# Reordering a fused cross-attention, local-attention and expert kernel: small products between scores and weighing, rows normalised a batch ahead, a new first tile, and wider weight pieces

**Profiler page.** How to read it: one execution, slowest core, us unless ns; L and a number is a source line. 1 busy time by engine, 2 the same in 40 slices (tenths; PEclk the granted TensorE clock), 3 DMA queues, 4 the chain that set the end, 5 groups by cost and what they waited for, 6 DMA issues and landing times.

```text
span 791.0 us, 26602 instructions
## 1 busy us (share of the span) xinstructions
PE 716.1 (91%) x9191; PEld 608.5 (77%) x9192; DVE 474.5 (60%) x1389; ACT 453.0 (57%) x1070; POOL 433.4 (55%) x566
## 2 busy tenths in 40 slices
PE   4799999999999999999999674999999999997995
PEld 3688788888888888888888573787888788875874
DVE  1455666676667666766677638998952990288000
ACT  2556566666666666666666205656657557563752
POOL 6356555555555555555554411577576776674543
PEclk9899999999999999999999996999999999999998
DMA  5322222322332233333322801229124422271000
GB/s 168 88 80 75 75 74 86 86 73 73 86 86 73 73 86 86 72 74 86 86 73 88 320 28 50 80 85 324 41 94 156 135 100 85 85 243 32 20 7 1
DMA packets 55007, 73.85 MB, mean 93 GB/s; under 512 B 5839, under 2 KB 40688, under 8 KB 54962
## 3 DMA queue, kind: packets, MB, share of 16 engines
q1 hardware_dynamic: 49716, 60.96, 25.8%
q0 software_dynamic: 2944, 8.13, 3.4%
q10 hardware_dynamic: 2304, 4.20, 1.4%
HBM read 66.91 MB, written 7.27 MB: 94 GB/s over the span
## 4 chain that ended last, share of the span: by engine, by line
PE 67%; DVE 10%; issue 10%; POOL 4%; DMA 3%; ACT 3%; SPq 1%; POOLq 1%; DVEq 0%; ACTq 0%
PE ps_s L1459 14%; PE ps_kv L1181 8%; PE ps_p L1220 5%; PE ps_kv L1173 5%; PE ps_o L1206 4%; PE ps_s L1192 4%; PE ps_p L1411 3%; PE ps_o L1479 3%; PE ps_kv L1411 3%; DVE w L1158 3%; DVE w L1155 3%; PE ps_m L1316 2%; PE ps_m L1312 2%; PE ps_m L1270 2%; PE ps_s L1443 2%
## 5 line engine op out<-in xcount | busy, mean ns | idle before, releaser
L725 ACT ACTIVATE prob<-prob,neg_max 128x257 f32<-128x257 f32 x256 | 112.8, 501 | 68.6 <-DVE neg_max L912 68.5
L912 DVE CUSTOM_DVE_ANT_0 prob<-ps_s,mask_add 128x257 f32<-128x257 f32 x256 | 95.5, 420 | 50.7 <-PE ps_s L1192 50.5
L1155 DVE CAST w<-w_raw 128x512 fp32r<-128x512 f32 (+1 forms) x108 | 68.2, 632 | 66.8 <-DMA w_raw<-in_L_ffn_W_dram 60.4
L1158 DVE TENSOR_TENSOR w<-w_raw,w 128x512 fp32r<-128x512 f32 (+1 forms) x128 | 102.8, 803 | 5.1 <-DVE w L1158 0.9
L1459 PE MATMUL ps_s<-w,h_hi 128*128 x368 | 93.9, 406 | 12.5 <-DVEq L1161 7.0
L568 POOL TENSOR_TENSOR ctx_parts<-ctx_raw,ctx_parts 128x512 fp32r<-128x512 f32 x64 | 82.3, 1286 | 37.6 <-ACT ctx_parts L720 37.4
L1173 PE MATMUL ps_kv<-ctx_parts,wkv_hi 128*128 128x256 f32 x512 | 86.7, 297 | 10.3 <-DVE wkv_hi L1025 10.3
L1459 PEld LDWEIGHTS ps_s<-w,h_hi 128*128 128x128 f32 x368 | 68.6, 190 | 32.4 <-issue 17.8
L1181 PE MATMUL ps_kv<-wkv_hi,ctx_parts 128*128 128x256 f32 x512 | 87.1, 299 | 2.7 <-ACT kT L729 0.3
L1220 PE MATMUL ps_p<-ident,prob 128*128 128x128 f32 x512 | 80.1, 277 | 0.9 <-DVE probT L934 0.8
L1173 PEld LDWEIGHTS ps_kv<-ctx_parts,wkv_hi 128*128 128x128 f32 x512 | 71.4, 191 | 11.7 <-issue 10.3
(11 more groups left out here) (198 smaller groups left out, 1523.9 us busy)
## 6 DMA issues: line engine op xcount, KB each, us to landing
w_raw<-in_L_ffn_W_dram SPq DMA_DIRECT2D x24, 1024.0 KB, 7.9
ctx_raw<-in_ctx_turned_dram SPq DMA_DIRECT2D x64, 256.0 KB, 3.4
mask_add<-mask_dram SPq DMA_DIRECT2D x64, 128.5 KB, 3.3
rows_dram<-x3n ACTq DMA_DIRECT2D x16, 256.0 KB, 3.7
w_raw<-in_L_ffn_W_dram SPq DMA_DIRECT2D x8, 512.0 KB
xt<-in_x_dram SPq DMA_DIRECT2D x16, 128.0 KB, 2.6
xr<-in_x_dram SPq DMA_DIRECT2D x16, 128.0 KB, 2.3
slot_x<-rows_dram,slot_ids POOLq DMA_INDIRECT x23, 3.7
```

Of the source, the lines that this page charges most:

```text
L725: a.activation(prob[:, g, :], prob[:, g, :], ACT.Exp, bias=neg_max[:, g:g + 1], scale=-1.0).then_inc(exp_done, 1)
L912: d.tensor_tensor_reduce(prob[:, r, :], ps_s[r][:, 0:J], mask_add[:, k, :], -(HD ** -0.5), 3.0e38, ALU.add, ALU.min, neg_max[:, r:r + 1]). ...
L1155: d.tensor_copy(w[:, b, HI, part], raw[:, b, part]).then_inc(rounded, 1)
L1158: d.tensor_tensor(w[:, b, LO, part], raw[:, b, part], f32(w[:, b, HI, part]), ALU.subtract).then_inc(rounded, 1)
```

**Timings so far.**

| | before |
|---|---|
| time, median of 3 runs | 791.76 us (791.49 to 793.59) |
| profiled execution, own time | 792.73 us, span 791.0 us |
| PE busy | 716.1 us, 91% of the span |
| DVE busy | 474.5 us, 60% |
| ACT busy | 453.0 us, 57% |
| POOL busy | 433.4 us, 55% |
| chain that ended last | PE 67%, DVE 10%, issue 10%, POOL 4%, DMA 3%, ACT 3% |

**Computes.**

```python
# x (64, 32, 256), ctx (64, 257, 192), all float32
x = x + xattn(layernorm(x), ctx)      # 16 heads of 16; k = ctx @ Wk, v = ctx @ Wv, q = x @ Wq; softmax over 257; @ Wo
x = x + local_attn(layernorm(x))      # window of 5 neighbours in the 32 rows of a batch entry, weights 256 x 256
x = x + ffn(layernorm(x))             # argmax router over 8 experts; one expert for each of the 2048 rows:
                                      # gelu(x @ W1 + b1), 256->1024; gelu(h @ W2 + b2), 1024->512; h @ W3 + b3, 512->256
```

**Patch.** In the loop, TensorE puts a small product between the scores and the weighing in every step, where before the weighing followed the scores and the small product came later. The queries of the next tile come in step 0 ahead of the values, not in step 1. The rows of a tile are normalised at the end of step 3, one step earlier than before, and no longer between the masking of the third and of the fourth group of scores. The turning of the third normalisation's rows moves behind the local attention's query-key product. In the opening the loads are issued from two queues in another order (keys' weights ahead of values' weights, mask early, second tile's rows early), the key and value weights are rounded and split apart from each other, the rows are turned and the queries made ahead of the keys, and idle TensorE turns the identity to fill time. The low parts of the expert weights are no longer waited for within a matrix piece, W3 is split in pieces of 512 columns instead of 256, and 34 instead of 20 filler transposes follow the routing.

```diff
@@ sync engine (SP): opening loads @@
-            sp.dma_start(last_ctxT[:, :, :], last_turned.rearrange("(c p) b -> p c b", p=P)).then_inc(last_in, 16)
-            load_ctx(0, 0)
-            for i, w in enumerate((Wk, Wv)):
-                sp.dma_start(wkv[:, i, 0, :], w[0:P, :]).then_inc(kv_in, 16)
-                sp.dma_start(wkv[0:C2, i, 1, :], w[P:C, :]).then_inc(kv_in, 16)
-                sp.dma_start(wkv[C2:P, i, 1, :], w[P:C, :]).then_inc(kv_in, 16)
-            sp.dma_start(wq[:, :, :], Wq.rearrange("(c p) n -> p c n", p=P)).then_inc(wq_in, 16)
-            sp.dma_start(mask_bytes[:, :], mask).then_inc(mask_bytes_in, 16)
-            for b in range(1, BT):
-                load_ctx(0, b)
+            sp.dma_start(wkv[:, 0, 0, :], Wk[0:P, :]).then_inc(k_in, 16)
+            sp.dma_start(wkv[0:C2, 0, 1, :], Wk[P:C, :]).then_inc(k_in, 16)
+            sp.dma_start(wkv[C2:P, 0, 1, :], Wk[P:C, :]).then_inc(k_in, 16)
             sp.wait_ge(mask_done, 1)
             sp.dma_start(mask_dram, mask_rows[:, :]).then_inc(mask_stored, 16)
+            sp.dma_start(wkv[:, 1, 0, :], Wv[0:P, :]).then_inc(v_in, 16)
+            sp.dma_start(wkv[0:C2, 1, 1, :], Wv[P:C, :]).then_inc(v_in, 16)
+            sp.dma_start(wkv[C2:P, 1, 1, :], Wv[P:C, :]).then_inc(v_in, 16)
+            load_ctx(0, 1)
+            sp.wait_ge(mask_stored, 16)
+            load_mask(0, 0)
+            sp.wait_ge(xn1_done, 1)
+            load_x(xt, 1, x_in)
+            load_ctx(0, 2)
+            for b in range(1, BT):
+                load_mask(0, b)
+            load_ctx(0, 3)
             for dst, w in ((wo, Wo), (wr, Wr)):
                 sp.dma_start(dst[:, :, :], w.rearrange("(c p) n -> p c n", p=P)).then_inc(w_in, 16)
-            sp.wait_ge(mask_stored, 16)
-            for b in range(BT):
-                load_mask(0, b)
...
@@ GpSimd (POOL): opening @@
                     scale_of(0, 0)
                     shift_ctx(0, 0)
                     split_ctx(0, 0)
-
-                    pool.wait_ge(mask_bytes_in, 16)
-                    g.tensor_scalar(mask_rows[:, :], mask_bytes[:, :], 1.0, -MASKED, ALU.subtract, ALU.mult).then_inc(mask_done, 1)
+                    pool.wait_ge(m_emptied, turn(T, 1) + 1)
+                    place_queries(0)
                     shift_ctx(0, 1)
+                    scale_of(0, 1)
                     split_ctx(0, 1)
+                    for b in range(1, BT):
+                        place_queries(b)
                     shift_ctx(0, 2)
+                    return
...
+                    if k == 3 and next_rows(T):
+                        scale_of(0, T + 2)
...
@@ ScalarE (ACT): opening @@
+                    act.dma_start(mask_bytes[:, :], mask).then_inc(mask_bytes_in, 16)
+                    act.dma_start(last_ctxT[:, :, :], last_turned.rearrange("(c p) b -> p c b", p=P)).then_inc(last_in, 16)
+                    act.dma_start(ctx_raw[:, 0, :, :], ctx_turned[0].rearrange("(c p) j -> p c j", p=P)).then_inc(ctx_in[0], 16)
+                    act.wait_ge(consts, 1)
+                    a.activation(row_inv[:, 0:1], neg_half[:, :], ACT.Exp, bias=neg_half[:, 0:1])
+                    act.dma_start(wq[:, :, :], Wq.rearrange("(c p) n -> p c n", p=P)).then_inc(wq_in, 16)
+                    act.wait_ge(k_in, 16 * 3)
+                    a.copy(wkv_hi[:, 0, :, :], wkv[:, 0, :, :]).then_inc(wk_rounded, 1)
                     round_ctx(0, 0)
-                    act.wait_ge(kv_in, 16 * 6)
-                    a.copy(wkv_hi[:, :, :, :], wkv[:, :, :, :]).then_inc(wkv_split, 1)
+                    copy_q(T)
+                    act.wait_ge(v_in, 16 * 3)
+                    a.copy(wkv_hi[:, 1, :, :], wkv[:, 1, :, :]).then_inc(wv_rounded, 1)
+                    copy_k(0)
                     round_ctx(0, 1)
-                    copy_k(0)
                     copy_v(0, 0)
+                    return
...
@@ VectorE (DVE): order of an iteration @@
+                    dve.wait_ge(mask_bytes_in, 16)
+                    d.tensor_scalar(mask_rows[:, :], mask_bytes[:, :], 1.0, -MASKED, ALU.subtract, ALU.mult).then_inc(mask_done, 1)
                     normalise(0, 0, xt[:, :], xn1[:, :], xn1_done)
+                    dve.wait_ge(wk_rounded, 1)
+                    split_first_rows(0, wk_split)
                     middle(T, 0)
-                    last_rows()
+                    split_last_rows(0, wk_split)
+                    dve.wait_ge(wv_rounded, 1)
+                    split_first_rows(1, wv_split)
+                    split_last_rows(1, wv_split)
                     return
                 for k in range(BT):
                     n = BT * T + k
-                    if k == 0 and has_q:
-                        dve.wait_ge(x_in, 16 * (T + 2))
-                        moments_of(0, T + 1, xt[:, :])
-                    if k == 2 and has_local:
-                        normalise(2, T - 2, x3n[:, 0:D], x3n[:, D:2 * D], xn3_done)
+                    opening = isinstance(T, int) and T == 0 and k == 0
+                    if opening:
+                        dve.wait_ge(x_in, 32)
+                        moments_of(0, 1, xt[:, :])
                     if k == 1 and has_local:
                         dve.wait_ge(lexp_done, T - 1)
                         d.reciprocal(lrow_inv[:, :], lrow_sum[:, :]).then_inc(linv_done, 1)
+                    at = 3 if opening else 2
                     if in_tiles(T):
-                        mask_scores(T, n, k, range(3))
+                        mask_scores(T, n, k, range(at))
                     if k == 2:
                         middle(T, k)
-                    if k == 0 and has_q:
-                        normalise(0, T + 1, xt[:, :], xn1[:, :], xn1_done)
+                    if opening:
+                        normalise(0, 1, xt[:, :], xn1[:, :], xn1_done)
                     if in_tiles(T):
-                        mask_scores(T, n, k, range(3, 4))
+                        mask_scores(T, n, k, range(at, GROUPS))
+                    if k == 0:
+                        middle(T, k)
+                    if k == 2 and has_local:
+                        normalise(2, T - 2, x3n[:, 0:D], x3n[:, D:2 * D], xn3_done)
                     if k == 1 and has_out:
                         add_input(T)
+                    if isinstance(T, int) and T == 0 and k == 0:
+                        last_rows()
                     if not first and exists(T, k - 1) and not (isinstance(T, int) and BT * T + k > B):
                         finish_batch(T if k else T - 1, (k - 1) % BT)
-                    if k != 2:
+                    if k % 2:
                         middle(T, k)
+                    if k == 3 and next_rows(T):
+                        dve.wait_ge(x_in, 16 * (T + 3))
+                        moments_of(0, T + 2, xt[:, :])
                     if in_tiles(T):
                         copy_probT(n)
                     end(T, k)
+                    if k == 3 and next_rows(T):
+                        normalise(0, T + 2, xt[:, :], xn1[:, :], xn1_done)
...
@@ VectorE: splitting the expert weights @@
-                    quarter = (columns.stop - columns.start) // 4
-                    for at in range(columns.start, columns.stop, quarter):
-                        part = slice(at, at + quarter)
+                    for at in range(columns.start, columns.stop, 512):
+                        part = slice(at, at + 512)
                         if not early:
                             d.tensor_copy(w[:, b, HI, part], raw[:, b, part]).then_inc(rounded, 1)
                             k += 1
                             dve.wait_ge(rounded, k)
-                        d.tensor_tensor(w[:, b, LO, part], raw[:, b, part], f32(w[:, b, HI, part]), ALU.subtract).then_inc(rounded, 1)
-                        k += 1
-                        dve.wait_ge(rounded, k)
-                    dve.sem_inc(ready, 1)
+                        last = d.tensor_tensor(w[:, b, LO, part], raw[:, b, part], f32(w[:, b, HI, part]), ALU.subtract)
+                        if at + 512 == columns.stop:
+                            last.then_inc(ready, 1)
+                        elif early:
+                            last.then_inc(rounded, 1)
+                            k += 1
+                            dve.wait_ge(rounded, k)
...
@@ TensorE (PE): small products @@
+            def turn_next_rows(T):
+                _, _, has_local = parts(T)
+                my_turn(T, 0)
+                if isinstance(T, int) and T == 1:
+                    pe.wait_ge(fused_copied, 4)
+                pe.wait_ge(xn1_done, T + 2)
+                for c in range(2):
+                    last = t.transpose(ps_m[:, c * P:(c + 1) * P], xn1[:, c * P:(c + 1) * P], ident[:, :])
+                if not has_local:
+                    last.then_inc(m_filled, 1)
+
+            def queries(T):
+                if isinstance(T, int) and T < 0:
+                    pe.wait_ge(wq_in, 16)
+                my_turn(T, 1)
```

(162 more changed lines are left out.)

71 lines of the change are left out of this document (38 added, 33 removed).

**After the run.** The edit saved 4.1% of the run time.

| | before | after |
|---|---|---|
| time, median | 792.67 us (791.49 to 794.66, 4 runs) | 760.29 us (758.60 to 763.91, 4 runs) |
| ratio to before | | 0.9587, 95% interval 0.9559 to 0.9616 |
| profiled execution | 792.73 us, span 791.0 us | 763.91 us, span 762.2 us |

A forecast was written before the change was run, and what follows sets the result against it. TensorE was taken to set the pace, with only its short gaps and the first tile's stall to win. Opening 12, loop 12, clock 2.5 and weights 1 made 27.5 us, so 764 us, range 756 to 776 us.

The forecast's parts named there:

- Opening: Kernel's start: key weights and second tile's rows loaded early bring first turned probabilities from 26.49 to about 14 us, 12 us gained.
- Small products between scores and weighing: Loop over tiles: a small product covers the 0.15 us gap ahead of the weighing in 64 steps, 9.6 us.
- Rows normalised early: Loop: normalisation moved from between third and fourth masking gives at most 0.4 us in each of 15 tiles, 6 us.
- The loop's sum: Loop over tiles: 12 us taken of 15.6 us, since small products now stand closer to their producers on VectorE.
- Clock behind the routing: First expert products, at clock 0.50 for about 4 us: fillers reaching up to them may give back 2.5 us.
- Weight pieces: Expert weights: wider pieces and fewer waits give about 1 us, an estimate, because TensorE rarely waits for weights.
- The rival, slower by waits behind the scores: Loop: small products wait 0.8 us for VectorE in each of 64 steps, 51 us, about 815 us; chance of slower 0.06.

**Why the prediction was right in its sum, and where its terms missed.**

The change took 760.29 us where 764 us were forecast (756 to 776 us). The main cause: no product was taken away; the new order fills TensorE's waits, in the loop over tiles and in the opening, and TensorE's idle time fell from 74.9 us to 44.7 us in the profiled executions. In the loop a tile fell from 26.39 us to 25.29 us, and TensorE's recorded busy time in one tile of after is 25.30 of 25.30 us. In the opening the first probabilities were turned at 16.40 us instead of 26.49 us.

- **Opening, forecast 12 us.** The prediction said that the first masking stood behind the load of the second tile's rows, and that early loads would bring the first turned probabilities from 26.5 us to about 14 us. They came at 16.4 us, and at the next scores the lead was 10.4 us. With that one load put back to the end of the opening, the changed kernel took 767.75 us, and 6.9 of those 10.4 us were lost. The rest, 3.5 us, is seen in the traces only: in that run the load, though last of the opening again, went out at 15.79 us and not at 19.24 us, because the loads ahead of it went out earlier. That the first scores start 7.0 us earlier, at 11.62 us, is needed too, as the first masking follows them at 12.61 us; this part was not tried alone.
- **Small products between scores and weighing, forecast 9.6 us.** They were to cover a wait for ScalarE's copy of the turned probabilities, 0.15 us in 64 steps. This held in kind, at a little less than its size: with the weighing alone put back behind the scores, gaps of 0.15 and 0.25 us were there again, a tile grew by 0.52 us, 7.8 us in 15 tiles, and the kernel took 767.45 us.
- **Rows normalised early, forecast at most 6 us.** Done alone in the kernel before it gave 0.33 us a tile, and shortened the first step of the third iteration by 2.2 us; the kernel took 787.59 us against 793.97 us without it, 6.7 us less by the ratio. The mechanism and the size held.
- **The loop's sum, forecast 12 us, is the first step that missed.** The prediction cut 15.6 us to 12 us, because the small products now stand closer to their producers on VectorE. No such wait shows. And it gave the queries' new place no price: with the queries put behind the values of step 0, that step grew by 0.47 us, most of it because the values then wait for the copied keys, and the kernel took 767.99 us. In the traces the loop from the second tile's first to the last tile's first scores fell by 13.6 us, and in that stretch the changed kernel lost about 2.8 us to a low clock (last section), so that by estimate the order itself is worth some 16 us.
- **Clock behind the routing, forecast 2.5 us.** The 34 fillers now reach to the gathered rows. With 20 of them in the changed kernel the granted clock fell from 1.00 to 0.50, the first expert product took 2.07 us and not 1.20 us, and the second layer began 1.6 us later, counted from the last scores. The term held in kind; its effect on the whole kernel, 764.01 us, is not clear of the noise. The Trainium skill ("TensorE: Matmul & The Clock Gate", section "What's actually happening") says that "the default state is throttled, and activity releases the throttle"; the trace agrees, with 0.50 behind an idle stretch of 6.29 us and 1.00 before the end of the fillers.
- **Weight pieces, forecast 1 us, is the second step that missed.** The prediction reasoned that TensorE rarely waits for weights. By number that is so, but not by length: before the change it waited three times for split weights, 7.0 us in all and 4.7 us at the longest. With the weights split the old way, in width and with the waits, the changed kernel took 768.28 us, 6 to 8 us more, and TensorE waited 8.0 us for split weights against 3.9 us in the change. With the old pieces TensorE reached the second layer 2.8 us earlier than before the change, counted from the last scores, and behind the first wait for weights 0.9 us of that lead were left: when TensorE comes earlier, VectorE's pace decides how much of the lead is kept. In the change VectorE has split what is there by 505.2 us and then waits for the next load; with the old pieces it first waits for one at 553.8 us. Leaving out the wait let the next cast start 0.11 us earlier for each pair of 512 columns. The Trainium skill ("VectorE: DVE Perf Modes", section "The DRAIN you can't avoid") reports that a semaphore behind each of a chain of copies cost nothing extra, and that a next operation that is not held starts earlier; for the cast behind a subtraction the trace agrees with the second, with 0.61 us against 0.72 us.
- **The rival, slower by waits behind the scores (815 us),** did not show: no small product of the loop waited for its input.

The parts overlap: undone one by one they cost 5.8, 6.2, 2.9, 6.2 and 6.6 us by the ratios, and the early rows alone gave 6.7 us. That is 34.4 us, while the whole change gave 0.0413 of 792.67 us, 32.7 us. In the two profiled executions, which differ by 28.8 us, the opening, the loop, the stretch up to the second expert layer and the rest gained 10.4, 13.8, 2.4 and 2.2 us, where 12, 12, 2.5 and 1 us were forecast. So the forecast sum came out near the result in part by luck: two terms were too small (loop, weights), one was a little too large (opening), and the loop's term left out a price and took off another without cause. Not tried alone were the fillers of the opening, the early key weights and the new place of the third normalisation's rows.

**What to carry to other kernels.**

Where one engine is busy almost all the time, look at each short gap for the copy that ends just ahead of it, and put there a product whose inputs have long been ready. Price every move of the new order, and not only those that the change's name tells. Judge the waits of the engine that sets the pace by their total length, not by their number: three waits for weights made 7.0 us here. Once that engine arrives earlier it can wait longer still: price a speed-up of its supplier against the new arrival, not the old one.

**What the runs showed of the hardware that was not expected.**

The clock of TensorE fell in the profiled execution of after although TensorE was recorded as busy all the time. The timeline and the stretches of after:

```profile
38.02 1.84 PE L1350 MATMUL ps_m<-lbias,lw_turned 128*128 128x1 f32 x16
```

```profile
38.00:40.00 2.00, 2.00 (x21) 2.00 (x19) 0.72 (x1) 0.85 (x2) 2.00 (x4) 1.00 0.18 25
...
41.00:42.00 1.00, 1.00 (x14) 0.30 (x4) 0.27 (x1) 0.00 (x0) 0.78 (x6) 0.50 0.75 247
...
46.00:48.00 2.00, 2.00 (x15) 2.00 (x14) 1.59 (x3) 0.99 (x3) 1.30 (x2) 0.76 0.21 75
```

The row shows 16 of twenty products of one column each, about 2.3 us in all. Behind them the granted clock stood at 0.50 from about 40 to 47 us, and the step took 8.87 us against 6.10 us in the next tile. The kernel before makes the same products at 48.6 us and kept its clock in the profiled execution; of the eight kernels' profiled executions six show such a fall and two do not, with a cost of 0.9 to 2.8 us in the step behind them. That the narrow products cause it was not tried.
